# A language-model tower: the up projection of the feed-forward in five full-height products per block instead of six of 96 rows, the down projection issued one batch behind

## The diff under test

1. The weights and data of the up projection are packed into tiles of 128 rows. High and low parts of 192 channels, taken in the three pairs hi-hi, hi-lo and lo-hi, are 576 rows; they are laid out as five tiles `w0c` of 128 rows (the last half of the fifth is zero) against three data tiles `zc`. Each block is five products, K=128. Nine transfers fill `w0c` during the last batch of attention, and a memset on GpSimd the zero half.
2. The transposition gives 128 and 64 channels instead of 96 and 96; both are issued ahead of block 5. The low part is three operations of 64 rows each.
3. TensorE issues the down projection of batch n-1 behind the blocks of batch n, one token tile at a time, each in its own bank; VectorE adds the residual per tile. `hs`, and the data tiles, have two buffers.

```diff
+W0_USES = [(0, 0), (1, 1), (2, 2), (3, 0), (4, 1)]
+W0_PIECES = [(0, 0, 0, 0, 96), (0, 96, 1, 0, 32), (1, 0, 1, 32, 64), (1, 64, 0, 0, 64), (2, 0, 0, 64, 32),
+             (2, 32, 1, 0, 96), (3, 0, 0, 0, 96), (3, 96, 1, 0, 32), (4, 0, 1, 32, 64)]
...
-        hs, fz = tiles(x_room, 0), tiles(x_room, 1)
+        hs, fz = [tiles(x_room, 0), tiles(wide, 20)], tiles(x_room, 1)
...
+        zc = [over(f"zc{k}", [P, 3, S], F32R, places["part0"] + k * 3 * S * 4) for k in range(2)]
+        w0c = over("w0c", [P, 5, HID], F32R, places["q_even"])
...
         def ffn_transpose(pe, n, c):
-            pe.wait_ge(f_z, NT * n + NT)
-            wait(pe, f_zl, 2 * n)
+            width = (P, D - P)[c]
+            if c == 0:
+                pe.wait_ge(f_z, NT * n + NT)
+                wait(pe, f_zl, 3 * n)
             for t in range(NT):
-                last = pe.transpose(ps[0:C, 4 + c, t * P:(t + 1) * P], fz[:, t, c * C:(c + 1) * C], ident[:, :])
+                last = pe.transpose(ps[0:width, 4 + c, t * P:(t + 1) * P], fz[:, t, c * P:c * P + width], ident[:, :])
...
-        def ffn_low(dve, n, c):
-            dve.wait_ge(f_zh, 2 * n + c + 1)
-            dve.tensor_tensor(fz_lo[:, c, :], ps[0:C, 4 + c, :], fz_hi[:, c, :].bitcast(F32),
-                              ALU.subtract).then_inc(f_zl, 1)
+        def ffn_low(dve, n, k):
+            half_p = P // 2
+            dve.wait_ge(f_zh, 2 * n + 2)
+            for to, (at, c) in zip(((half_p, 1), (0, 2), (half_p, 2)), ((0, 0), (half_p, 0), (0, 1))):
+                dve.tensor_tensor(zc[k][to[0]:to[0] + half_p, to[1], :], ps[at:at + half_p, 4 + c, :],
+                                  zc[k][at:at + half_p, c, :].bitcast(F32), ALU.subtract).then_inc(f_zl, 1)
...
@@ vector
-            def sequence(n, k, last=False, norms=True):
-                if not last:
-                    for c in range(2):
-                        ffn_low(dve, n + 1, c)
-                for i in range(2):
-                    result(n, k, i)
-                if norms:
-                    norm(n + 2, k)
+            def sequence(n, k, first=False, norms=True):
+                if norms:
+                    ffn_variances(dve, n + 2, k)
+                if not first:
+                    result(n - 1, 1 - k, 0)
+                ffn_low(dve, n + 1, 1 - k)
+                if not first:
+                    for t in range(1, NT):
+                        result(n - 1, 1 - k, t)
+                if norms:
+                    ffn_normalise(dve, n + 2, k)
...
@@ tensor
             def up(n, k, m):
                 if m == 0:
-                    pe.wait_ge(f_zl, 2 * n + 2)
+                    pe.wait_ge(f_zl, 3 * n + 3)
                 wait(pe, f_act, HC * n + m - 3)
-                for c in range(2):
-                    for j, (w, part_z) in enumerate(((w0_hi, fz_hi), (w0_hi, fz_lo), (w0_lo, fz_hi))):
-                        last = pe.matmul(ps[:, (2 * k + m) % 4, :], w[:, c, m * P:(m + 1) * P],
-                                         part_z[:, c, :], start=(c == 0 and j == 0), stop=(c == 1 and j == 2))
+                for j, (w, z_part) in enumerate(W0_USES):
+                    last = pe.matmul(ps[:, (2 * k + m) % 4, :], w0c[:, w, m * P:(m + 1) * P], zc[k][:, z_part, :],
+                                     start=(j == 0), stop=(j == len(W0_USES) - 1))
                 last.then_inc(f_up, 1)
 
-            def down(n, k, i):
-                wait(pe, f_res, 2 * (n - 1) + i + 1)
-                for t in range(2):
-                    for m in range(HC):
-                        if i == 0 and t == 0:
-                            pe.wait_ge(f_act, HC * n + m + 1)
-                        last = pe.matmul(ps[:, 6 + i, t * D:(t + 1) * D],
-                                         act_s[k][:, m, (2 * i + t) * P:(2 * i + t + 1) * P], w1[:, m, :],
-                                         start=(m == 0), stop=(m == HC - 1))
+            def down(n, k, t):
+                wait(pe, f_res, NT * n + t - 1)
+                for m in range(HC):
+                    if t == 0:
+                        pe.wait_ge(f_act, HC * n + m + 1)
+                    last = pe.matmul(ps[:, 6 + t % 2, 0:D], act_s[k][:, m, t * P:(t + 1) * P], w1[:, m, :],
+                                     start=(m == 0), stop=(m == HC - 1))
                 last.then_inc(f_dn, 1)
 
-            def sequence(n, k, last=False):
+            def sequence(n, k, first=False, last=False):
                 for m in range(HC):
+                    if m == HC - 1 and not last:
+                        for c in range(2):
+                            ffn_transpose(pe, n + 1, c)
                     up(n, k, m)
-                    if m in (4, 5) and not last:
-                        ffn_transpose(pe, n + 1, m - 4)
-                for i in range(2):
-                    down(n, k, i)
+                if not first:
+                    for t in range(NT):
+                        down(n - 1, 1 - k, t)
...
+            for t in range(NT):
+                down(B - 1, 1, t)
```

More of the change, by code:

```diff
@@ L100, in tower @@
     with ExitStack() as top:
+        places = {}
         def sb(name, shape, dt, ctx=top):
+            places[name] = -(-nc.sbuf_base // 32) * 32
             return ctx.enter_context(nc.sbuf_tensor(name, shape, dt))
@@ L539, in tower, with over @@
         hin, yin = [tiles(rest_room, 0), tiles(wide, 0)], [tiles(rest_room, 1), tiles(wide, 1)]
-        hs, fz = tiles(x_room, 0), tiles(x_room, 1)
+        hs, fz = [tiles(x_room, 0), tiles(wide, 20)], tiles(x_room, 1)
         hb = [tiles(wide, 2 + k) for k in range(2)]
-        res = [tiles(wide, 4 + k) for k in range(2)]
-        act_s = [wide[:, (6 + 4 * k) * NT * D:(6 + 4 * k) * NT * D + HC * S].rearrange("p (m n) -> p m n", m=HC)
+        res = [h0, z]
+        act_s = [wide[:, (4 + 4 * k) * NT * D:(4 + 4 * k) * NT * D + HC * S].rearrange("p (m n) -> p m n", m=HC)
                  for k in range(2)]
-        fz_hi, fz_lo = zT_hi, zT_lo
+        def over(name, shape, dt, at):
+            return nc.alloc_sbuf_tensor_at(name, shape, dt, offset=at)
+        zc = [over(f"zc{k}", [P, 3, S], F32R, places["part0"] + k * 3 * S * 4) for k in range(2)]
+        w0c = over("w0c", [P, 5, HID], F32R, places["q_even"])
         st3 = sb("st3", [P, NT, 6], F32)
@@ L560, in tower @@
         f_dn, f_res = sem("f_dn"), sem("f_res")
+        d_w0c, p_w0c = sem("d_w0c"), sem("p_w0c")
         def load_sums(sp, n, k):
@@ L570, in ffn_variances @@
             dve.wait_ge(f_ld[k], 16 * (n - k) + 32)
-            wait(dve, f_hb, NT * n)
+            wait(dve, f_hb, NT * (n - 1))
             wait(dve, f_z, NT * n)
-            dve.tensor_tensor(hs, hin[k], yin[k], ALU.add).then_inc(f_h, 1)
+            dve.tensor_tensor(hs[k], hin[k], yin[k], ALU.add).then_inc(f_h, 1)
             dve.wait_ge(f_h, n + 1)
             for t in range(NT):
-                dve.bn_stats(st3[:, t, :], hs[:, t, :]).then_inc(f_st, 1)
+                dve.bn_stats(st3[:, t, :], hs[k][:, t, :]).then_inc(f_st, 1)
             wait_apart(dve, f_st, NT * n + NT, passed)
@@ L585, in ffn_deviations, with ffn_normalise @@
             pool.tensor_tensor(rstd3[:, :], ve3[:, :], half[:, 0:NT], ALU.pow).then_inc(f_rstd, 1)
-        def ffn_normalise(dve, n):
+        def ffn_normalise(dve, n, k):
             dve.wait_ge(f_rstd, n + 1)
@@ L590, in ffn_normalise, with ffn_high @@
             for t in range(NT):
-                dve.tensor_scalar(fz[:, t, :], hs[:, t, :], mv3[:, t, 0:1], rstd3[:, t:t + 1],
+                dve.tensor_scalar(fz[:, t, :], hs[k][:, t, :], mv3[:, t, 0:1], rstd3[:, t:t + 1],
                                   ALU.subtract, ALU.mult).then_inc(f_z, 1)
         def ffn_transpose(pe, n, c):
-            pe.wait_ge(f_z, NT * n + NT)
-            wait(pe, f_zl, 2 * n)
+            width = (P, D - P)[c]
+            if c == 0:
+                pe.wait_ge(f_z, NT * n + NT)
+                wait(pe, f_zl, 3 * n)
             for t in range(NT):
-                last = pe.transpose(ps[0:C, 4 + c, t * P:(t + 1) * P], fz[:, t, c * C:(c + 1) * C], ident[:, :])
+                last = pe.transpose(ps[0:width, 4 + c, t * P:(t + 1) * P], fz[:, t, c * P:c * P + width], ident[:, :])
             last.then_inc(f_zt, 1)
-        def ffn_high(act, n, c):
+        def ffn_high(act, n, k, c):
+            width = (P, D - P)[c]
             act.wait_ge(f_zt, 2 * n + c + 1)
-            wait(act, f_up, HC * n)
-            act.copy(fz_hi[:, c, :], ps[0:C, 4 + c, :]).then_inc(f_zh, 1)
-        def ffn_low(dve, n, c):
-            dve.wait_ge(f_zh, 2 * n + c + 1)
-            dve.tensor_tensor(fz_lo[:, c, :], ps[0:C, 4 + c, :], fz_hi[:, c, :].bitcast(F32),
-                              ALU.subtract).then_inc(f_zl, 1)
+            if c == 0:
+                wait(act, f_up, HC * (n - 1))
+            act.copy(zc[k][0:width, c, :], ps[0:width, 4 + c, :]).then_inc(f_zh, 1)
+        def ffn_low(dve, n, k):
[4 more added lines that the diff above has]
```

(89 more changed lines are left out.)

## The computation

```
h = token_stage(ids)                       # embedding, layer norm, trace memory, output projection
h = h + attention(layernorm(h))            # 12 heads of 16, out projection
h = h + ffn(layernorm(h))                  # 192 -> 768 -> 192

def ffn(x):
    W0 = w_fc * C0;  b0 = b_fc * c0b       # C0, c0b, C1, c1b: mixed coefficient masks
    h  = gelu_tanh(x @ W0.T + b0)          # 16 x 512 x 768
    W1 = w_proj * C1;  b1 = b_proj * c1b
    return h @ W1.T + b1                   # 16 x 512 x 192
```

## The kernel as it stood

| what | us |
|---|---|
| median of 3 runs | 1356.71 |
| lowest and highest run | 1352.39, 1357.23 |
| span of the profiled execution | 1352.3 (this execution's own time: 1352.3) |
| first product of the feed-forward starts at | 1068.67 |

### One profiled run, no edit

How to read it: one execution, slowest core, us unless ns; L and a number is a source line. 1 busy time by engine, 2 the same in 40 slices (tenths; PEclk the granted TensorE clock), 3 DMA queues, 4 the chain that set the end, 5 groups by cost and what they waited for, 6 DMA issues and landing times. The chain is left out here.

```text
span 1352.3 us, 21260 instructions
## 1 busy us (share of the span) xinstructions
PE 1221.1 (90%) x6612; PEld 697.7 (52%) x6612; DVE 868.6 (64%) x1805; ACT 676.8 (50%) x895; POOL 307.9 (23%) x276
## 2 busy tenths in 40 slices
PE   2677567999999999999999999999998799999998
PEld 1666422344444444344444444444433588888887
DVE  3444868887787877777777777777771344444441
ACT  0454210666666666566566566666667332222222
POOL 6871424202202112022022121220200111111110
PEclk9989755999999999999999999999999899999999
DMA  6225243133242251342423413313300122221110
GB/s 161 68 67 167 67 123 100 47 106 98 68 119 81 68 133 48 94 109 55 118 84 71 128 51 90 114 56 101 109 20 29 67 71 71 70 70 61 64 61 24
DMA packets 95618, 111.80 MB, mean 83 GB/s; under 512 B 14177, under 2 KB 82496, under 8 KB 95552
## 3 DMA queue, kind: packets, MB, share of 16 engines
q1 hardware_dynamic: 92480, 104.76, 26.7%
q0 software_dynamic: 3072, 6.30, 1.8%
HBM read 66.37 MB, written 44.04 MB: 82 GB/s over the span
## 5 line engine op out<-in xcount | busy, mean ns | idle before, releaser
L905 DVE TENSOR_REDUCE mx<-ps 128x1 f32<-128x512 f32 x768 | 514.0, 687 | 161.4 <-PE ps L1031 145.0
L806 ACT ACTIVATE wide<-ps 128x1024 f32<-128x1024 f32 x384 | 382.5, 1025 | 84.0 <-PE ps L1048 81.1
L1061 PE MATMUL ps<-wide,kaug 128*32 128x512 f32 x1536 | 203.1, 604 | 1.1 <-ACT wide L806 1.1
L1031 PE MATMUL ps<-k_even,q_even 96*128 96x512 bf16 x384 | 156.7, 413 | 8.6 <-DVE mx L905 8.5
L1271 ACT ACTIVATE wide<-ps,b 128x512 f32<-128x512 f32 x96 | 66.0, 687 | 191.4 <-PE ps L1331 191.4
L1031 PE MATMUL ps<-wide 96*128 96x512 bf16 x384 | 147.4, 385 | 12.1 <-DVE mx L905 11.4
L729 POOL TENSOR_TENSOR rest<-x,part 96x1024 f32<-96x1024 f32 x32 | 68.3, 2134 | 300.1 <-ACT part L787 300.1
L1341 PE MATMUL ps<-w,wide 128*128 128x192 f32 x768 | 127.5, 326 | 0.0
L1341 PEld LDWEIGHTS ps<-w,wide 128*128 128x128 f32 x768 | 124.5, 190 | 0.1
L1048 PE MATMUL ps<-wide 98*128 98x512 bf16 x384 | 113.9, 379 | 2.9 <-ACT wide L806 2.9
L1048 PE MATMUL ps<-q_even,k_even 98*128 98x512 bf16 x384 | 115.5, 382 | 0.0
(11 more groups left out here) (138 smaller groups left out, 1696.8 us busy)
## 6 DMA issues: line engine op xcount, KB each, us to landing
parts_d<-part SPq DMA_DIRECT2D x48, 384.0 KB, 3.4
wide<-parts_d SPq DMA_DIRECT2D x288, 64.0 KB, 2.5
q_even<-parts_d SPq DMA_DIRECT2D x144, 64.0 KB, 2.6
k_even<-parts_d SPq DMA_DIRECT2D x144, 64.0 KB, 2.7
lnx_d<-wide SPq DMA_DIRECT2D x16, 384.0 KB, 5.0
h_d<-h SPq DMA_DIRECT2D x16, 384.0 KB, 2.4
y_d<-z_or_y SPq DMA_DIRECT2D x16, 384.0 KB, 2.7
out<-wide SPq DMA_DIRECT2D x16, 384.0 KB, 2.8
```

What stands on the lines that cost most here:

```text
L806: act.activation(E[:, u % 2, s % 4, :, :], ps[:, 2 * (s % 2):2 * (s % 2) + 2, :], ACT.Exp, scale=SCALE).then_inc(a_exp, 1)
L905: dve.tensor_reduce(mx[:, k % NT, k // NT:k // NT + 1], ps[:, 4 + k % 2, :], AX_X, ALU.max).then_inc(v_mx, 1)
L1031: pe.matmul(ps[:, 4 + k % 2, :], qs[par][0:ST, h, t * P:(t + 1) * P], ks[par][0:ST, h, :], start=True, stop=True).then_inc(t_mx, 1)
L1061: last = pe.matmul(ps[32 * j:32 * j + 32, 6, :], kaug[par][:, t, 4 * (u // 2) + j, :], E[:, u % 2, j, i, :], start=(t == 0), stop=(t == NT ...
```

## Forecast, written ahead of the run

The prediction took TensorE to set the time in the feed-forward. From 1356.7 us it took 22.4 (products) and 1.5 (transpositions) and added 5 (start), giving 1337.8; it forecast 1337 us, 8 in 10 between 1331 and 1345.

## On the chip

Change in run time: -1.5%.

The changed kernel takes 1336.58 us (median of four runs) against 1356.97 us before: 20.4 us less, a ratio of 0.985 with a 95% interval of 0.9824 to 0.9875. One of the four runs was disturbed (its granted clock was 0.737, the profiled run's 0.948) and is left out of the ratio, though not of the median; the other three took 1333.68 to 1337.32 us. The forecast was 1337 us, between 1331 and 1345.

The account below looks back on a forecast made before the run.

Parts of the forecast that it names:

- Six of 36 products less, 1.40 us a batch: Up projection on TensorE: six of 36 products go, saving 1.40 us per batch, 22.4 us over sixteen.
- The pace stays at 0.233 us: Up projection: each product streams the same 512 columns with 96 or 128 rows filled, so it still takes 0.233 us.
- The delay by a batch removes little, since no wait stands ahead of the down projection: Feed-forward on TensorE: issuing the down projection a batch later gains little, as nothing waits ahead of it; no size given.
- Transpositions, 0.1 us a batch: Feed-forward: the eight transpositions, issued together, save perhaps 0.1 us per batch, 1.5 us in all.
- About 5 us given back at the start: First batches of the feed-forward: more TensorE idle time and slower products after it lose about 5 us against before.
- The wait ahead of batch 1: Block 0 of batch 1: TensorE idles about 2.2 us more for high parts, batch 2's statistics and three low parts.
- The wait for the normalised batch 1: In batch 0, without a down projection behind its blocks: TensorE waits about 2.7 us, against 1.51 us before.
- The rival, a lower clock from 128 filled rows: Feed-forward: granted clock falls to say 0.85 over 265 us, adding about 45 us, ending near 1385 us; slower given 0.02.
- The sum: Whole kernel: 1356.7 - 22.4 - 1.5 + 5 = 1337.8 us, forecast as 1337 us.

## Review

### Why the prediction was right

**The main cause.** The kernel is 20.4 us faster because TensorE, which the feed-forward waits for, has one product of six less in each of 96 blocks, and because VectorE now takes the statistics of batch n+2 ahead of the results, into a second buffer of the sum. Neither alone gives much. Five products in the old order brought a batch from 17.28 to 17.03 us and the kernel from 1357.3 to 1351.1 us; the new order with six products brought a batch to 17.07 us and the kernel to 1355.1 us, which can't be told from before; both together brought a batch to 15.53 us. With the statistics alone put back behind the results, a batch went up to 16.87 us and the kernel to 1347.7 us.

**Six of 36 products less, 1.40 us a batch.** Right. With a sixth product of 128 rows put back in each block, a batch took 16.89 instead of 15.53 us, 0.227 us for each. That 96 or 128 rows cost the same is right too: cut to 96 rows, 25 products still took 5.98 us.

**The pace stays at 0.233 us.** Slightly off: it fell to 0.227 us, 0.18 us a batch and 2.9 us in all. Neither the number of rows nor the number of products does it (six products of 128 rows and five of 96 rows keep 0.227 us; six of 96 rows in the old tiles have 0.233 us). The tiles, their addresses and the order of the products also changed; which of these it is was not tried.

**"The delay by a batch removes little, since no wait stands ahead of the down projection."** This was the wrong reading of the schedule, though it did no harm to the number. The wait was ahead of the transpositions, not of the down projection, and it hid in a row that I took for nothing. The timeline of the kernel before, at the first transposition of a batch:

```profile
1216.10 2.28 DVE L591 TENSOR_SCALAR x<-x,mv,rstd 128x192 f32<-128x192 f32 x4 [1.23 <-POOL rstd L585]
...
1218.52 0.40 PEld L598 LDWEIGHTS ps<-ident,x 128*96 128x96 f32 x4 [0.44 <-issue]
```

The normalisation ends at 1218.38 us, and the weights of the transposition are loaded at 1218.52 us, after 0.44 us of idle time. TensorE's products show no gap there, since the last one's modelled end, 1218.12 + 0.40 us, reaches just to the transposition. But that transposition starts 0.40 us behind the last product, and the batch's second one only 0.23 us behind its (1220.17 and 1220.40 us), so TensorE waits some 0.2 us. So before the change TensorE and the chain of the normalisation were already level: the chain took as long as five blocks of six products. From the first product of these blocks to the transposition it was 7.31 us (1211.21 to 1218.52), and with five products to a block in the old order it was still 7.28 us (1215.92 to 1223.20), though TensorE needs 5.7 us. Until the chain was moved a shorter up projection could gain only in the sixth block, which stands behind the transposition: from there to the down projection it took 2.08 instead of 2.32 us, nearly all of the 0.25 us a batch that the packing gained by itself. My sum took for granted that VectorE would be ready, from its share of busy time (four tenths), and only the three low parts were looked at. What moved the chain is the place of the statistics, not the delay: with the down projection back in its own batch a batch still took 15.53 us. I priced the right schedule without seeing which part of it carried the gain.

**Transpositions, 0.1 us a batch.** The order gave 0.21 us a batch with six products, most of it the wait just named. With 1.40 and 0.18 us that makes 1.79 us; a batch went down by 1.75 us.

**About 5 us given back at the start.** Twice what it came to. The wait ahead of batch 1 came as forecast (2.79 us, for about 2.2), for the reason given: statistics first, then three low parts. The wait for the normalised batch 1 did not: 0.39 us instead of 2.7, since the first 25 products, most of them at the lower clock level (a mean granted clock of 0.57 from 1076 to 1084 us, against 0.79 before), took 8.74 us. From the first product to that of batch 1, with a down projection of 7.66 us added, the changed kernel takes 21.83 us against 21.86 us before, so the start forfeits a batch's 1.75 us and no more; the block boundary adds 0.7 us. That is about 2.5 us. The delay of the down projection costs more than that: without it the stage was 3.1 us shorter (254.6 against 257.7 us) and the kernel took 1329.5 us.

**The rival, a lower clock from 128 filled rows.** It didn't happen: the granted clock is 1.00 from 1100 to 1300 us in both kernels.

**The sum.** The forecast of 19.7 us was made of 23.9 less 5 us and rounding; by the traces it should have been 24.3 us in 14 batches, 1.6 us in the last and nothing in the first, 25.9 us in the feed-forward, and -0.7 us at the boundary: some 25 us. The medians show 20.4 us, with an interval that ends at about 24 us. So it was partly luck that the forecast fell on the measured median: it gave back too much at the start, and the few runs of the changed kernel lost time ahead of the feed-forward, which nobody forecast. Its profiled run is 8.5 us late there, in steps, of which the last three stand where the granted clock is 0.77 to 0.86 and the kernel before had 1.00. The other kernels speak against a part of the change in this. The median less the stage of the profiled run is 1078.9 us for the changed kernel, 1073.4 us for the one before, and between 1071.6 and 1074.9 us for all six others, five of which have the same transfers and the same memset. The one with the sixth product put back has all of the changed kernel's code up to there, and its ten runs give 1071.6 us. I take the difference for chance in the clock; what slowed just these runs is not shown.

### What to carry to other kernels

When TensorE's share is near full, ask of each input it needs how long before its use it is ready; where an engine's chain ends just before the use (here 0.14 us before the weights were loaded), TensorE and that chain are both the limit, and taking work from one alone gives little (here 0.25 us a batch, where TensorE had 1.58 us less to do). Move the chain's early links (here the sum and the statistics) in front of the work they don't depend on, which costs one more buffer, before delaying a whole stage by a batch. A delay costs its fill: here 3.1 us, for nothing in the steady state.

### What the runs showed of the hardware

- VectorE's normalisation of four tiles of 128x192 takes 1.24 us by itself and 2.25 to 2.28 us while GpSimd sums pairs of tiles in SBUF at the same time; in the kernels with the old order that stood in the chain. The Trainium skill has a mechanism for this on the page "SBUF — State Buffer", section "SBUF: two separate sides": VectorE, in a two-port mode or with two inputs in SBUF, and GpSimd take one pair of ports in turn, each for a whole instruction, and the other is blocked. The trace agrees for VectorE, with 0.31 against 0.57 us a tile. It doesn't show GpSimd blocked: its four sums take 2.24 us alone and 2.29 to 2.39 us beside VectorE.
- The code ahead of the feed-forward, the same but for nine transfers and a memset, ended between 1068.7 us and 1077.9 us in these profiles. In that of the changed kernel the last three steps against the kernel before stand at single stretches in which part of the time is spent at 1.2 GHz (means of 0.77, 0.83 and 0.86), in the kernel with the down projection in its own batch the clock is 1.00 at two of these three places (440 to 455 and 1028 to 1040 us).
- Products of fp32r with the same 512 columns start 0.233 us apart in one arrangement of tiles and 0.227 us in another, whatever their rows.
